# A four-layer graph network: degrees on TensorE, residual input turned from its transpose, gates ahead, the last graph by tiles

## The edit

The change has six parts.

1. The degrees: TensorE multiplies `adjT` with a column of ones into two columns of a PSUM bank, and VectorE adds epsilon; ScalarE's pass over `adj` is gone. The loads are put in a new order, with `adj` last.
2. `x` is no longer loaded. TensorE transposes `xT` into the free half of the aggregate's bank, and the residual is read from there.
3. The gate times the norm, and the other branch times one minus the gate, are formed ahead of the aggregate, so that the mix behind it takes two operations.
4. VectorE adds the LayerNorm's epsilon too, and GpSimd only takes the inverse root.
5. The rest of the split of `x2T` and `x3T` is taken straight from PSUM, so the whole copy comes after it.
6. The end of the last graph goes by tiles through separate banks: the residual is put into the projection's bank by a transpose, VectorE reads its statistics from PSUM, and each tile is stored by itself. All five programs have a new order.

```diff
+            load_xT(0)
+            load_adjT(0)
             load_rows()
             load_consts(D, START["ident"], "w0_het")
             load_consts(START["ident"], LAYER_START, "front_const")
             load_xT(1)
+            load_adjT(1)
+            load_xT(2)
+            load_adjT(2)
+            load_xT(3)
+            load_split(0)
+            load_conv2()
+            load_consts(LAYER_START, SPLIT_START, "layer_const")
+            load_adjT(3)
+            load_adj(0)
...
-                pool.tensor_scalar(shifted, var, eps, None, ALU.add).then_inc(shifted_ready, 1)
                 pool.wait_ge(shifted_ready, g + 1)
                 pool.tensor_tensor(dst, shifted, minus_half[:], ALU.pow).then_inc(dst_ready, 1)
...
             def moments_of(k, g, src):
...
+                dve.wait_ge(moments_ready[k], T * (g + 1))
+                dve.tensor_scalar(var_eps[k][:], moments[k][:, :, 1], EPS / 4 if k == 2 else EPS, None, ALU.add).then_inc(var_eps_ready[k], 1)
...
+            def front_gates(g):
+                for t in range(T):
+                    dve.tensor_scalar(gate_norm[:, g % 2, t], gate_tanh[:, g % 2, t], 1.0, norm[:, g, t:t + 1], ALU.add, ALU.mult
+                                      ).then_inc(ready["gate_norm"], 1)
...
+                dve.scalar_tensor_tensor(out=kept_het[:, g % 2], in0=gate_tanh[:, g % 2], scalar=-1.0, in1=het[:, g % 2], op0=ALU.add,
+                                         op1=ALU.mult).then_inc(ready["kept_het"], 1)
...
             def front_mix(g):
-                for t in range(T):
-                    dve.scalar_tensor_tensor(out=hom_het[:, t], in0=turned[:, t * D:(t + 1) * D], scalar=norm[:, g, t:t + 1],
-                                             in1=het[:, g % 2, t], op0=ALU.mult, op1=ALU.subtract).then_inc(ready["hom_het"], 1)
-                dve.scalar_tensor_tensor(out=gated[:], in0=gate_tanh[:, g % 2], scalar=1.0, in1=hom_het[:], op0=ALU.add,
-                                         op1=ALU.mult).then_inc(ready["gated"], 1)
-                dve.scalar_tensor_tensor(out=mixed[:, g % 2], in0=gated[:], scalar=0.5, in1=het[:, g % 2], op0=ALU.mult,
-                                         op1=ALU.add).then_inc(ready["mixed"], 1)
+                dve.tensor_tensor(hom_gated[:], turned[:, 0:N].rearrange("p (t d) -> p t d", t=T), gate_norm[:, g % 2], ALU.mult
+                                  ).then_inc(ready["hom_gated"], 1)
...
+                dve.scalar_tensor_tensor(out=mixed[:, g % 2], in0=hom_gated[:], scalar=0.5, in1=kept_het[:, g % 2], op0=ALU.mult,
+                                         op1=ALU.subtract).then_inc(ready["mixed"], 1)
...
             def split_x2T(n):
-                dve.wait_ge(ready["x2T"], n + 1)
                 dve.wait_ge(ready["x2T_hi"], n + 1)
-                dve.tensor_tensor(x2T_lo[:, n % 2], x2T[:, n % 2], x2T_hi[:, n % 2].bitcast(F32), ALU.subtract).then_inc(ready["x2T_lo"], 1)
+                dve.tensor_tensor(x2T_lo[:, n % 2], node[:, 0:N], x2T_hi[:, n % 2].bitcast(F32), ALU.subtract).then_inc(ready["x2T_lo"], 1)
...
+            def finish_last_moments(t):
+                dve.wait_ge(ready["wo_p"], BATCH + t)
...
+                dve.bn_stats(stats[3][:, t], last_out[t][:, N:N + D]).then_inc(stats_ready[3], 1)
...
+            def degree(g):
...
+                for t in range(T):
+                    for k in range(T):
+                        last = pe.matmul(score[0][:, N + t:N + t + 1], adjT_in[:, g, k, t * P:(t + 1) * P], ones[:], start=k == 0, stop=k == T - 1)
...
             def front_aggregate(g):
...
+                for t in range(T):
+                    pe.transpose(turned[:, N + t * P:N + (t + 1) * P], xT_in[:, g, t * P:(t + 1) * P], const("ident"))
...
+            def project_last(t):
+                pe.wait_ge(ready["oT_all"], BATCH + t)
+                pe.matmul(last_out[t][:, N:N + D], oT_all[:, t * P:(t + 1) * P], const("wo"), start=False, stop=True, skip_group_check=True
+                          ).then_inc(ready["wo_p"], 1)
...
             turn_x2(0)
-            project_hom(3)
-            gin_aggregate(1)
+            degree(3)
+            warm(1)
             embed(0)
+            gin_aggregate(1)
             message(0)
             gin_hidden(1)
             conv2_hi_hi(0, 0)
...
-            turn_sums(3)
-            turn_o(3)
-            project(3)
+            turn_last_sums(0)
+            turn_last_sums(1)
+            turn_last_o(0)
+            residual_last(0)
+            turn_last_o(1)
+            residual_last(1)
+            project_last(0)
+            project_last(1)
```

More of the change, by code:

```diff
@@ L54, with gnn_stack_kernel @@
 CONV2_PARTS = [slice(taps.start * D, taps.stop * D) for taps in TAP_PARTS]
-def gnn_stack_kernel(nc, x, xT, adj, adjT, packed, rows, conv2, out):
+def gnn_stack_kernel(nc, xT, adj, adjT, packed, rows, conv2, out):
     ctx = ExitStack()
@@ L230, in gnn_stack_kernel @@
         split_loaded = [sem(f"split{k}_loaded") for k in range(len(SPLIT_COLUMNS))]
-        loaded = {name: [sem(f"{name}{g}_loaded") for g in range(BATCH)] for name in ("adj", "adjT", "x", "xT")}
+        loaded = {name: [sem(f"{name}{g}_loaded") for g in range(BATCH)] for name in ("adj", "adjT", "xT")}
         y_ready = [sem(f"y{k}_ready") for k in range(4)]
@@ L458, in _ @@
             layer_norm(3, 2)
-            layer_norm(3, 3)
+            last_layer_norm(0)
+            last_layer_norm(1)
         @block.scalar
@@ L492, in front_gate @@
                 act.wait_ge(ready["het_p"], g + 1)
-                wait(act, "gated", g - 1)
+                wait(act, "kept_het", g - 1)
                 by_tile = het_bank(g)[:].rearrange("p (t c) -> p t c", t=T)
@@ L498, in front_het @@
                 act.wait_ge(ready["het_p"], g + 1)
-                wait(act, "mixed", g - 1)
+                wait(act, "kept_het", g - 1)
                 by_tile = het_bank(g)[:].rearrange("p (t c) -> p t c", t=T)
-                act.activation(het[:, g % 2], by_tile[:, :, 0:D], ACT.Copy).then_inc(ready["het"], 1)
+                act.activation(het[:, g % 2], by_tile[:, :, 0:D], ACT.Copy, scale=0.5).then_inc(ready["het"], 1)
             def front_exp(g):
@@ L631, in keep_sums, with keep_last_sums, keep_last_oT @@
                 act.activation(oT[:], att[:].rearrange("p (g n) -> p g n", g=2), ACT.Copy).then_inc(ready["oT"], 1)
+            def keep_last_sums(t):
+                act.wait_ge(ready["pv"], 2 * BATCH)
+                cols = slice(t * P, (t + 1) * P)
+                act.activation(oT[:, :, cols], att[:].rearrange("p (g n) -> p g n", g=2)[:, :, cols], ACT.Copy).then_inc(ready["oT"], 1)
+            def keep_last_oT(t):
+                act.wait_ge(ready["o_pT"], BATCH + t)
+                act.activation(oT_all[:, t * P:(t + 1) * P], last_turned[t][:, 0:P], ACT.Copy).then_inc(ready["oT_all"], 1)
             def keep_oT(e):
@@ L695, in _ @@
             seed(0, 3)
+            hidden(2)
             exponentials(0, 1)
-            conv_out(1)
-            hidden(2)
+            exponentials(0, 2)
+            keep_turned(0, 0)
             round_nmpT(1)
-            keep_turned(0, 0)
+            exponentials(0, 3)
             seed(0, 4)
             seed(0, 5)
-            exponentials(0, 2)
-            exponentials(0, 3)
+            reset_gate(1)
             keep_turned(0, 1)
+            front_exp(3)
+            round_x2T(2)
+            candidate(1)
+            keep_x2T(2)
+            update_gate(1)
+            keep_turned(0, 2)
             seed(0, 6)
-            reset_gate(1)
-            keep_turned(0, 2)
             seed(0, 7)
-            update_gate(1)
-            keep_x2T(2)
-            candidate(1)
+            conv1_out(2)
             exponentials(0, 4)
+            exponentials(0, 5)
+            keep_turned(0, 4)
             messages(2)
-            conv1_out(2)
-            keep_turned(0, 4)
-            exponentials(0, 5)
+            squares(2)
             exponentials(0, 6)
+            keep_turned(0, 5)
+            round_x3T(1)
             exponentials(0, 7)
-            keep_turned(0, 5)
             keep_x3T(1)
+            round_factors(2)
+            keep_turned(0, 6)
+            round_keys(1)
             seed(1, 0)
-            squares(2)
-            round_factors(2)
             round_queries(1)
-            round_keys(1)
-            keep_turned(0, 6)
             seed(1, 1)
             nearness(2)
-            exponentials(1, 0)
             seed(1, 2)
             seed(1, 3)
+            keep_values(1)
+            exponentials(1, 0)
+            exponentials(1, 1)
             keep_sums(0)
-            keep_values(1)
-            exponentials(1, 1)
-            keep_turned(1, 0)
             keep_hT(3)
+            round_nmpT(2)
             seed(1, 4)
             seed(1, 5)
+            hidden(3)
+            conv_out(2)
+            keep_turned(1, 0)
             exponentials(1, 2)
@@ L804, in _ @@
             keep_turned(3, 7)
```

(172 more changed lines are left out.)

375 lines of the change are left out of this document (173 added, 202 removed).

## What the kernel has to compute

```python
def L0(x, adj, W_t, b_t, W_h, theta):
    norm = (adj.sum(-1) + 1e-6) ** -0.5                     # from the degrees
    f_hom = adj @ ((x @ theta) * norm) * norm
    f_het = x @ W_h
    gate = sigmoid(x @ W_t + b_t)
    return elu(gate * f_hom + (1 - gate) * f_het)
x = layernorm(x + L0(x, adj, ...))
x = layernorm(x + L1(x, adj, ...))   # relu(((1 + eps) x + adj @ x) @ W1 + b1) @ W2 + b2
x = layernorm(x + L2(x, adj, ...))   # 17-tap convolution, exp(-distance) * adj message, GRU
x = layernorm(x + L3(x, adj, ...))   # attention with 8 heads, edge bias, mask, output projection
```

## Baseline

| | before |
|---|---|
| median of 3 runs (lowest to highest) | 149.68 us (148.99 to 150.06) |
| the profiled execution's own time | 150.08 us |
| its span in the profile, slowest core | 148.3 us (cores 146.5 to 148.3) |
| TensorE matmul busy | 134.2 us (90%) |
| VectorE busy | 103.0 us (69%) |
| ScalarE busy | 98.3 us (66%) |
| GpSimd busy | 68.2 us (46%) |

### Profiler output for the unedited kernel

How to read it: one execution, slowest core, us unless ns; L and a number is a source line. 1 busy time by engine, 2 the same in 40 slices (tenths; PEclk the granted TensorE clock), 3 DMA queues, 4 the chain that set the end, 5 groups by cost and what they waited for, 6 DMA issues and landing times.

```text
span 148.3 us, 3270 instructions; the slowest of 8 cores (146.5 to 148.3 us)
## 1 busy us (share of the span) xinstructions
PE 134.2 (90%) x1100; PEld 113.7 (77%) x1100; DVE 103.0 (69%) x364; ACT 98.3 (66%) x227; POOL 68.2 (46%) x98
## 2 busy tenths in 40 slices
PE   6989787899989999999999999999999999899640
PEld 2376665899979898998996989999788878589330
DVE  6137755599588966989665577998579794678241
ACT  3347286693394579999997999986668745266210
POOL 2056772895507942222308502038930079993202
PEclk9999999999999999999999999999999999999955
DMA  3799994000000000000000000001000000000110
GB/s 102 162 269 316 309 326 152 5 0 0 4 0 2 0 4 0 0 2 0 4 0 0 7 0 0 0 7 35 0 0 4 0 0 4 0 0 3 39 35 35
DMA packets 4052, 6.78 MB, mean 46 GB/s; under 512 B 450, under 2 KB 2372, under 8 KB 3908
## 3 DMA queue, kind: packets, MB, share of 16 engines
q1 hardware_dynamic: 4036, 6.57, 14.7%
HBM read 6.05 MB, written 0.52 MB: 44 GB/s over the span
## 4 chain that ended last, share of the span: by engine, by line
PE 72%; ACT 8%; DVE 6%; issue 5%; DMA 3%; POOL 2%; SPq 1%; POOLq 1%; DVEq 0%; ACTq 0%
PE layer_bank_b L1330 15%; PE turn_bank L1470 8%; PE score_bank L1446 5%; PE att_bank L1497 5%; DMA consts<-in_packed 3%; PE node_bank L1277 3%; PE node_bank L1285 2%; PE layer_bank_a L1361 2%; ACT weights L615 2%; PE turn_bank L1476 2%; PE node_bank L1292 2%; PE att_bank L1515 2%; PE node_bank L1218 1%; PE turn_bank L1260 1%; PE node_bank L1400 1%
## 5 line engine op out<-in xcount | busy, mean ns | idle before, releaser
L312 POOL TENSOR_SCALAR var_eps<-moments 128x2 f32<-128x2 f32 x16 | 3.7, 230 | 52.0 <-DVE moments L870 51.9
L1031 DVE CUSTOM_DVE_ANT_0 weights<-score_bank,mask 128x256 f32<-128x256 f32 x44 | 16.1, 420 | 4.6 <-PE score_bank L1446 2.4
L1470 PE MATMUL turn_bank<-consts,weights 128*128 128x128 f32 x112 | 17.2, 276 | 0.9 <-DVE lowest L1031 0.4
L607 ACT ACTIVATE score_bank<-adj_in,minus_we 128x512 f32<-128x512 f32 x22 | 14.8, 684 | 2.3 <-DVE lowest L1031 1.3
L615 ACT ACTIVATE weights<-weights,lowest 128x256 f32<-128x256 f32 x32 | 13.9, 502 | 1.7 <-DVE lowest L1031 1.7
L1470 PEld LDWEIGHTS turn_bank<-consts,weights 128*128 128x128 f32 x112 | 12.6, 140 | 2.9 <-issue 2.1
L314 POOL TENSOR_TENSOR rstd<-var_eps,minus_half 128x2 f32<-128x2 f32 x16 | 11.5, 717 | 1.3
L359 POOL TENSOR_TENSOR edge<-edge,mask 128x512 f32<-128x512 f32 x10 | 11.7, 1168 | 0.8
L624 ACT ACTIVATE weightsT<-turn_bank 128x512 f32<-128x512 f32 x12 | 7.2, 597 | 6.6 <-PE turn_bank L1476 6.4
L1225 PE MATMUL layer_bank_c<-idle 128*128 128x512 bf16 x27 | 8.8, 460 | 1.3 <-POOL idle L317 1.3
L1330 PE MATMUL layer_bank_b<-c_hi,conv_lo 128*128 128x256 f32 x68 | 9.6, 287 | 0.0
(11 more groups left out here) (236 smaller groups left out, 413.0 us busy)
## 6 DMA issues: line engine op xcount, KB each, us to landing
weightsT<-in_conv SPq DMA_DIRECT2D x1, 1088.0 KB, 12.0
adj_in<-in_adj SPq DMA_DIRECT2D x4, 256.0 KB, 6.4
adjT_in<-in_adjT SPq DMA_DIRECT2D x4, 256.0 KB, 9.7
xT_in<-in_xT SPq DMA_DIRECT2D x4, 128.0 KB, 6.3
x_in<-in_x SPq DMA_DIRECT2D x4, 128.0 KB, 10.1
consts<-in_packed SPq DMA_DIRECT2D x1, 512.0 KB, 8.8
out<-result SPq DMA_DIRECT2D x4, 128.0 KB, 1.7
consts<-in_packed SPq DMA_DIRECT2D x1, 384.0 KB, 13.0
```

Of the source, the lines that this page charges most:

```text
L607: act.activation(score_bank(a, h)[:], adj_in[:, a].rearrange("p t m -> p (t m)"), ACT.Copy, scale=minus_we[:, h:h + 1]).then_inc(ready["se ...
L1031: dve.tensor_tensor_reduce(out=weights[:, h % GH, cols], in0=score_bank(a, h)[:, cols], in1=bias[:, cols], scale=1.0, scalar=HUGE, op0=ALU ...
L1470: last = pe.matmul(turn_bank(a, h)[:, k * N + t * P:k * N + (t + 1) * P], weights[:, h % GH, t * N + k * P:t * N + (k + 1) * P], const("id ...
```

## Timing with the edit

Change in run time: +0.29%.

The changed kernel takes 150.01 us (149.65 to 150.10, 20 runs) against 149.59 us before, a ratio of 1.0029 with a 95% interval of 1.0017 to 1.0040: slower by 0.3%, where 3.0 us less was forecast. One of the 20 runs of the kernel before took 163.85 us in the chip's slower state and is left out of the ratio. The profiled execution took 149.99 us, with a span of 148.2 us on its slowest core.

The account below looks back on a forecast made before the run. The prediction took TensorE as the bound from the first convolution on, so only the two ends could give: 2.0 us at the end plus 1.0 us at the front, 3.0 us saved, for 146.7 us (range 144.8 to 149.0 us).

Parts of the forecast that it names:

- The end, forecast 2.0 us saved: Serial chain from copying the sums to the last result: by tiles, 7.0 us becomes about 5.0 us.
- the projection was to halve for each tile: In the end: the projection of 1.24 us, which ran at the low clock, halves for each tile.
- The degrees' matmuls and the input's transposes fall into time that TensorE fills with idle products, and cost nothing: Front, on TensorE: this added work takes the place of idle products, at no cost in time.
- at the same moment, as the prediction had it: Front: first graph's mix hardly gains, since VectorE is held folding the batch norms until the same moment.
- I expect the convolution about 1 us earlier: Front: graph 0's convolution, at 29.99 us before, gains about 1 us from x2T's rest out of PSUM and embedding placed ahead.
- The wait of 1.33 us ahead of graph 1's aggregate: Front: unexplained 1.33 us wait before graph 1's aggregate, behind which graph 0's convolution starts at 29.99 us.
- The middle, "I count it as 0": From first convolution, TensorE full: two transposes more, a few short waits fewer; 0, uncertain by about 1.5 us.
- The rival named, the weights loaded late and a front 2 us later: Weights behind 1088 KB, new order: front 2 us later, middle loses 2 us, about 151.5 us; slower by over 1%: 0.09.

## Afterwards

### Why the prediction was wrong

**The main cause.** The end by tiles gave the 1.9 us that it should, and the new front gave them back and more. The kernel before with nothing but the end by tiles took 147.05 us; the changed kernel without the degrees of graphs 2 and 3 took 150.03 us on the same chip, and with four of GpSimd's edge biases moved 150.23 us. Of these 3.0 to 3.2 us some 1.5 to 1.7 us are the degrees' matmuls of graphs 0 and 1, which stand in TensorE's program ahead of graph 0's first aggregate. Before the change that aggregate started at 9.5 us, after it at 12.1 us, with no idle time of TensorE ahead of it. With all degrees' matmuls left out the kernel took 148.49 us, 1.7 us less than the 150.23 us beside it, and the last matmul of the last graph's weighing came at 138.5 instead of 140.1 us. With only graphs 2 and 3 left out it took 150.03 us, as the changed kernel's 150.01 us. The other 1.4 us (148.49 against 147.05 us) belong to the rest of the new front; they were read from the timelines, not isolated by a run (below).

**The end, forecast 2.0 us saved: right.** The chain from the copy of the sums to the last result shrank from 7.0 to 5.1 us. Put alone on the kernel before, it gave 147.05 us against 148.92 us. One step was mis-sized: the projection was to halve for each tile, from 1.24 us, and took 0.32 us, because the granted clock was 1.00 there (142 to 144 us) and 0.50 before. The inverse root, taken twice, cost 1.15 us by the chain of waits instead of 0.76 us.

**"The degrees' matmuls and the input's transposes fall into time that TensorE fills with idle products, and cost nothing": this step failed.** For the degrees of graphs 2 and 3 it was true: without them TensorE waited 0.7, 0.8 and 0.4 us between 20 and 30 us, where it waits 0.2 us with them. For graphs 0 and 1 it was wrong. The four matmuls of one graph, of one moving column each (eight records in the trace), took 0.79 us by the chain of waits, nearly as long as the 0.89 us of an aggregate's eight records with 128 columns, since each record comes with its weight load. First the loads of graph 1's degrees, then those of graph 0's aggregate:

```profile
10.79 0.97 PEld L1309 LDWEIGHTS score_bank<-ones,adjT_in 128*128 128x128 f32 x8
...
12.03 0.97 PEld L1340 LDWEIGHTS turn_bank<-hom_in,adjT_in 128*128 128x128 f32 x8
```

Eight loads take 0.97 us in both, about 0.11 us from one to the next; each record is about 0.19 us long and overlaps the following one. The Trainium skill, "TensorE: Matmul & The Clock Gate", section "LDWEIGHTS (loading the stationary operand)", says that the columns of the stationary operand set the time of a load, and not its rows. The trace agrees: loads of 128 columns are recorded with a mean of 182 ns where they have 32 rows and of 189 ns where they have 128. By the formula of that section of the Trainium skill, 128 columns take an estimated 107 ns, close to the 0.11 us from load to load here.

Nor was the room empty: from 7 to 31 us TensorE was busy for 20.68 of 24 us before and 23.54 us after. The idle products are in the program and stand between the real work; they give way to nothing unless the order removes them, and the change kept all 14 single ones, five of them, at 0.22 us each, ahead of graph 0's first aggregate. No run took them out. The input's two transposes ahead of that aggregate took 0.22 us; with the degrees left out it still began at 9.8 us, against 9.1 us before (medians over the cores). Beyond the work there is latency. The first norm now needs the transposed adjacency, a matmul and VectorE, and is ready at 9.6 us instead of 8.1 us; GpSimd takes the batch norms' roots behind it, and so VectorE, which folds them before the first mix, is free 1.5 us later, and not at the same moment, as the prediction had it. How much of the 1.5 to 1.7 us is matmul time and how much this latency, no run separates.

**"I expect the convolution about 1 us earlier": failed, and it would have without the degrees too.** The wait of 1.33 us ahead of graph 1's aggregate, which the prediction had left unexplained, was for ScalarE, by the program and the times: the aggregate writes the bank that holds the transposed features, and its program waits until ScalarE has copied them whole. The copy ended at 26.23 us, the aggregate began at 26.34 us:

```profile
25.86 0.37 ACT L523 ACTIVATE x2T<-node_bank 128x256 f32<-128x256 f32 x1
```

But 1.33 us was this wait on the slowest core; on the eight cores it was 0.35 to 1.33 us, about 0.6 us in the median. Taking the rest of x2T straight from PSUM and the embedding ahead of the aggregate did remove it. From graph 0's transposes to its convolution the median went from 4.9 to 4.8 us, although one graph's degrees (0.79 us) now lie in that stretch. The convolution still stands behind graph 1's aggregate, the messages and graph 1's hidden layer in either order. Without degrees it started at 28.9 us, as in the kernel before. There the layer's weights, loaded behind the convolution's, also arrived 0.4 us late.

**The middle, "I count it as 0": the full TensorE was right, but it began later than the prediction took it to begin.** From graph 0's near sum (the product with the messages, behind the convolution in the third layer) to the last weighing it is 101.3 us before and 101.1 us after. Between the start of graph 0's convolution and the near sum the new order takes 1.1 us more (7.45 us before, 8.57 us after; 8.56 us without degrees). Two parts of it can be read: 0.50 to 0.52 us of waiting for the distances' factors, on every core, and 0.48 us for a product that now comes ahead of the near sum instead of behind it, and is not lost. The rest, about 0.1 us, was not isolated. The factors were late because VectorE's operations on them took 1.45 and 0.83 us instead of 0.47 us each, beside GpSimd's split of the convolution's weights and the mask operation behind it. At 0.47 us each they would have been ready at about 35.5 us (an estimate), before TensorE ran out of work at 36.4 us. No run moved GpSimd's operations away to test this.

**The rival named, the weights loaded late and a front 2 us later:** the front was later, by 2.0 us at graph 0's second-layer aggregate and 1.5 us at the convolution, but mostly from the degrees. The late weights appeared only once the degrees were gone. GpSimd's edge biases, through which the chain of waits ran at the end, are not a cause: with four of them 7 us earlier the kernel took 150.23 us.

**Moving the degrees back** to ScalarE in the new order gave 149.04 us, 1.0 us less than 150.03 us beside it. A first try, in which a late load stood ahead of a gate in ScalarE's program, took 153.74 us. Neither reaches the 147.05 us of the kernel before with the end by tiles alone.

### What to carry to other kernels

Where one engine is full from some moment to the end, look at what decides when that moment comes: a delay of the first graph by some 1.6 us ahead of it reached the end whole, and 1.6 us of the same work a few microseconds later cost nothing. Filler work in a fixed program is not free room; new work replaces it only if the order takes it out. And a chain of waits that passes through an engine at the end does not show that this engine holds the time, if the engine that it hands to has no idle time there.

### What the runs showed of the hardware

A VectorE operation with two operands in SBUF took three times as long beside a GpSimd operation that reads SBUF, 1.45 us where the median of its four executions in this kernel is 0.48 us. The distances' first factor in the changed kernel (VectorE, then GpSimd in the same stretch):

```profile
34.66 1.45 DVE L977 SCALAR_TENSOR_TENSOR dist_l<-dist_l,consts,factor_l 128x256 fp32r<-128x256 f32 x1 [1.87 <-ACT dist_r L544]
36.04 0.83 DVE L977 SCALAR_TENSOR_TENSOR dist_r<-dist_r,consts,factor_r 128x256 fp32r<-128x256 f32 x1
```

```profile
33.02 2.82 POOL L345 TENSOR_TENSOR conv_lo<-weightsT,conv_hi 128x512 fp32r<-128x512 f32 x2
35.92 2.01 POOL L365 TENSOR_SCALAR mask<-adj_in 128x512 bf16<-128x512 f32 x1
```

The same operation took 0.47 us in the kernel before, where GpSimd was idle or on small operands. It ended 0.27 us after GpSimd's split did (36.11 against 35.84 us), as if it had waited for it. The Trainium skill, "SBUF — State Buffer", section "Who interferes with whom", says that a VectorE instruction with two SBUF inputs contends with a GpSimd instruction that reads SBUF. The trace agrees.

An idle time of 3.12 us of TensorE at 15 to 18 us, in the first try with the degrees on ScalarE, was followed by a lower granted clock: 0.50 from 18 to 22 us, and four matmuls in 2.08 us instead of 1.13 us. At the end of the kernel before, with idle times of 0.72, 0.81 and 0.47 us ahead of the projection, the clock was 0.50 from 142 to 144 us, and the projection's four records took 1.24 us. In the changed kernel the idle times of the end were 0.50 and 0.35 us, the clock from 142 to 144 us was 1.00, and two records of the projection took 0.32 us.
